# Two attentions and a mixture of experts: intermediate stacks stored as 128-row blocks, the second one's split moved into its projection

**Profiler page.** How to read it: one execution, slowest core, us unless ns; L and a number is a source line. 1 busy time by engine, 2 the same in 40 slices (tenths; PEclk the granted TensorE clock), 3 DMA queues, 4 the chain that set the end, 5 groups by cost and what they waited for, 6 DMA issues and landing times. The chain is left out here.

```text
span 1347.7 us, 23783 instructions
## 1 busy us (share of the span) xinstructions
PE 1043.8 (77%) x5894; PEld 741.8 (55%) x5895; DVE 825.3 (61%) x2258; ACT 564.6 (42%) x1143; POOL 655.2 (49%) x965
## 2 busy tenths in 40 slices
PE   4845999962997997289999998995688458999841
PEld 2524555531775765166656565653566247999720
DVE  7634677758564654499999999960323583333344
ACT  1224778853122121267766777760122203555400
POOL 3002333335562634067776777772642036666376
PEclk9986999985998989589999999997799758999955
DMA  5664644451544443325434434337796303445544
GB/s 155 187 200 124 190 107 114 108 127 42 164 151 142 160 148 143 120 85 135 148 107 130 134 108 141 105 125 205 204 263 197 110 0 111 132 132 130 107 127 120
DMA packets 177276, 183.25 MB, mean 136 GB/s; under 512 B 62914, under 2 KB 127201, under 8 KB 177218
## 3 DMA queue, kind: packets, MB, share of 16 engines
q1 hardware_dynamic: 157010, 150.79, 37.2%
q0 software_dynamic: 6048, 16.52, 5.4%
q10 hardware_dynamic: 14160, 15.26, 3.7%
HBM read 110.98 MB, written 71.40 MB: 135 GB/s over the span
## 5 line engine op out<-in xcount | busy, mean ns | idle before, releaser
L772 DVE CUSTOM_DVE_ANT_0 a_junk<-a_sc,keep_mask_qk 128x512 bf16<-128x512 f32 (+3 forms) x512 | 230.7, 487 | 78.5 <-PE a_sc L610 70.6
L575 POOL TENSOR_SCALAR_AFFINE_SELECT a_probs<-a_probs 128x128 f32<-128x128 f32 (+1 forms) x384 | 163.8, 431 | 216.4 <-ACT a_probs L732 215.0
L732 ACT ACTIVATE a_probs<-a_st 128x512 f32<-128x512 f32 (+1 forms) x384 | 193.8, 523 | 92.3 <-PE a_st L619 89.2
L626 PE MATMUL a_ob<-a_probs,a_vals 128*32 128x512 f32 (+7 forms) x1024 | 145.8, 461 | 3.2 <-POOL a_probs L575 2.4
L1087 POOL TENSOR_TENSOR rope_rot<-p_prod 128x512 f32<-128x512 f32 x64 | 81.1, 1285 | 119.0 <-DVE p_prod L1158 87.3
L609 PE MATMUL a_sc<-a_ka,a_qa 128*128 128x512 f32 (+3 forms) x256 | 88.4, 356 | 62.1 <-DVE a_km L787 30.5
L1705 POOL DMA_INDIRECT ex_xg<-an,ex_idc x78 | 79.6, 1020 | 58.7 <-POOL ex_idc L1702 42.9
L1385 PE MATMUL mx_op<-keep_ow,mx_oT 128*128 128x256 f32 x256 | 67.4, 422 | 34.1 <-POOL mx_oT L1405 32.7
L1777 DVE COPY ex_w<-keep_w 128x514 f32 x78 | 33.6, 431 | 95.7 <-ACT ex_hid L1761 93.3
L609 PEld LDWEIGHTS a_sc<-a_ka,a_qa 128*128 128x128 f32 x256 | 50.0, 195 | 73.5 <-issue 32.1
L619 PE MATMUL a_st<-a_qm,a_km 128*128 128x512 f32 (+3 forms) x256 | 86.7, 340 | 0.0
(11 more groups left out here) (259 smaller groups left out, 2362.1 us busy)
## 6 DMA issues: line engine op xcount, KB each, us to landing
ks<-rope_rot SPq DMA_DIRECT2D x56, 256.0 KB
qs<-rope_rot SPq DMA_DIRECT2D x56, 256.0 KB
o<-a_osb SPq DMA_DIRECT2D x48, 256.0 KB, 2.7
ye<-ex_y SPq DMA_DIRECT2D x78, 128.0 KB
vs<-rope_vout SPq DMA_DIRECT2D x16, 512.0 KB, 12.3
a_raw<-qs SPq DMA_DIRECT2D x64, 128.0 KB, 2.9
a_raw<-ks SPq DMA_DIRECT2D x64, 128.0 KB, 2.9
a_vals<-vs SPq DMA_DIRECT2D x16, 512.0 KB, 4.0
```

Of the source, the lines that this page charges most:

```text
L575: return pool.affine_select(out=cols, in_=cols, compare_op=ALU.is_ge, fill=0.0, base=0, pattern=[[0, cols.shape[1]], [1, P]], channel_mult ...
L626: mm = pe.matmul(ob[M * hh:M * hh + M, P * kb:S], vals[:, n % 2, kb, hq, :], probs[:, (4 * n + hq) % 8, KCOL[kb]:KCOL[kb] + KLEN[kb]], sta ...
L732: act.activation(probs[:, h % 8, lo:hi], st[:, lo:hi], ACT.Exp).then_inc(exp_done, 1)
L772: return dve.tensor_tensor_reduce(out=junk[:, qb, 0:n], in0=src, in1=c.mask_qk[:, S - n:S], scale=1.0, scalar=-3e38, op0=ALU.add, op1=ALU. ...
```

**Old kernel.**

| | before |
|---|---|
| median of 3 runs (range), us | 1350.73 (1347.58 to 1380.1) |
| profiled execution, us | 1349.38 |
| its span, us | 1347.7 |
| granted PE clock, mean | 0.879 |
| PE busy | 1043.8 us, 77% |
| DVE busy | 825.3 us, 61% |
| ACT busy | 564.6 us, 42% |
| POOL busy | 655.2 us, 49% |
| SP's DMA queue (q1) | 150.79 MB, 37.2% of 16 engines |

**Reference program.**

```python
def reference(x, ctx_1024, ...):                    # x, ctx: (4, 512, 256) float32
    x = x + xattn(layernorm(x), ctx_1024)           # 16 heads of 16, causal
    return x + ffn(layernorm(x))                    # below

# xattn: q = query @ wq + bq;  k, v from ctx;  softmax(q k^T / 4, causal) v @ wo + bo
def ffn(x):                                         # H = 16 heads of HD = 64, 31 experts, top 3
    xn = rmsnorm(x, gamma1)
    q, k, v = xn @ q_w + q_b, xn @ k_w + k_b, xn @ v_w + v_b      # (b, H, s, 64) each
    q, k = rope(q, theta), rope(k, theta)
    attn = softmax(where(causal, q k^T / 8, -inf))
    attn_out = (attn @ v) @ o_w + o_b + xn
    an = rmsnorm(attn_out, gamma2)
    shared = gelu(an @ sh_w1 + sh_b1) @ sh_w2 + sh_b2
    gates = top 3 of softmax(an @ router_w + router_b)
    routed = sum over the chosen experts of gate * (gelu(an @ re_w1 + re_b1) @ re_w2 + re_b2)
    return shared + routed + an + attn_out
```

**Change tried.**

- The scratch tensors of queries and keys become blocks of 128 rows: one store fills one contiguous block (128 x 512), and each head is gathered by its loads, rows of the parts interleaved over the partitions.
- The second projection makes the high part (ACT copy into a rounded format) and the low part (DVE subtraction) of each rotated half, and stores both: four stores of 256 KB a unit in place of two. The second attention loads the parts; one DVE copy and one ACT copy a head are left of its split. It has eight slots in place of four.
- The maxima are written in the rounded format by the reduction itself, and the copy after it goes.
- POOL starts its subtractions for the weights' low parts only after DVE has split the value bias.
- Buffers move: the products lie over the raw weights, residuals are allocated in the second projection, which now waits for their stores at its end.

```diff
-scratch("qs1", (B * H, SP1, S))
+scratch("qs1", (B * H // 8, 3, P, S))
-scratch("qs2", (B * H, D2, S))
+scratch("qs2", (QUADS, 2, 2, P, S))            # ks1, ks2 alike

 # project1, SP
-dst = (t["qs1"] if is_q else t["ks1"])[b * H + 8 * m:b * H + 8 * m + 8]
-parts = [(high, 0), (low, D1), (high, 2 * D1)] if is_q else [(high, 0), (high, D1), (low, 2 * D1)]
-for src, row in parts:
-    sp.dma_start(dst[:, row:row + D1, :], src[:, u % 4, :].bitcast(F32)).then_inc(stack_out[u % 4], 16)
+dst = (t["qs1"] if is_q else t["ks1"])[2 * b + m]
+for n, src in enumerate((high, low, high) if is_q else (high, high, low)):
+    sp.dma_start(dst[n], src[:, u % 4, :].bitcast(F32)).then_inc(stack_out[u % 4], 16)

 # project2, SP
-dst = t["ks2" if is_k else "qs2"][b * H + 4 * g:b * H + 4 * g + 4]
-for half in range(2):
-    sp.wait_ge(rotated, 2 * u + half + 1)
-    sp.dma_start(dst[:, 32 * half:32 * half + 32, :], rot[:, u % ROT, half, :]).then_inc(u_out[u % ROT], 16)
+def store_unit(u):                             # called one unit later than before
+    b, g, is_k = u // UNITS, u % UNITS // 2, u % 2
+    dst = t["ks2" if is_k else "qs2"][SB * b + g]
+    for part, (done, src) in enumerate(((rot_high, roth), (rot_low, rot))):
+        for half in range(2):
+            sp.wait_ge(done, 2 * u + half + 1)
+            sp.dma_start(dst[part, half], src[:, u % ROT, half, :].bitcast(F32)).then_inc(u_out[u % ROT], 16)

 # project2, ACT: called for unit u - 1, before the value half of unit u is copied
+def rotated_high(u):
+    if u >= ROT:
+        act.wait_ge(u_out[u % ROT], 64 * (u // ROT))
+    for half in range(2):
+        act.wait_ge(rotated, 2 * u + half + 1)
+        act.activation(roth[:, u % ROT, half, :], rot[:, u % ROT, half, :], ACT.Copy).then_inc(rot_high, 1)

 # project2, DVE: called for unit u - 1, after the products of unit u
+def rotated_low(u):
+    for half in range(2):
+        dve.wait_ge(rot_high, 2 * u + half + 1)
+        dve.tensor_sub(rot[:, u % ROT, half, :].bitcast(F32R), rot[:, u % ROT, half, :],
+                       roth[:, u % ROT, half, :].bitcast(F32)).then_inc(rot_low, 1)

 # project2, POOL
+pool.wait_ge(bias_set, 4)
 for i in range(3):
     low_weight(i)

 # attention, two=True
-SLOTS = 4 if two else 8
+SLOTS = 8
-sp.dma_start(raw[0:D2, r % 4, :], stacks_q[8 * it + r]).then_inc(loaded[r], 16)
-sp.dma_start(raw[D2:P, r % 4, :], stacks_k[8 * it + r]).then_inc(loaded[r], 16)
+ge(sp, st_done, it, 24, 3 * (r - SLOTS) + 3)
+head = slice(32 * (r % 4), 32 * (r % 4) + 32)
+quad_q, quad_k = stacks_q[2 * it + r // 4], stacks_k[2 * it + r // 4]
+for dst, src in ((qa[0:D2, r % SLOTS, :], quad_q[0]), (qa[D2:P, r % SLOTS, :], quad_q[1]),
+                 (ka[0:D2, r % SLOTS, :], quad_k[0]), (km[0:D2, r % SLOTS, :], quad_k[1])):
+    sp.dma_start(dst.bitcast(F32), interleaved(src[:, head, :])).then_inc(loaded[r], 16)
 # ACT's split
-act.activation(ka[0:D2, sl, :], raw[D2:P, r % 4, :], ACT.Copy).then_inc(split_act, 1)
 # DVE's split
-dve.tensor_copy(qa[0:D2, sl, :], q).then_inc(split_dve, 1)
-dve.tensor_copy(ka[D2:P, sl, :], k).then_inc(split_dve, 1)
-dve.tensor_sub(qa[D2:P, sl, :], q, qa[0:D2, sl, :].bitcast(F32)).then_inc(split_dve, 1)
-dve.tensor_sub(km[0:D2, sl, :], k, ka[D2:P, sl, :].bitcast(F32)).then_inc(split_dve, 1)
+dve.tensor_copy(ka[D2:P, sl, :], ka[0:D2, sl, :].bitcast(F32)).then_inc(split_dve, 1)
 # both attentions, DVE
-dve.tensor_copy(mxr[:, r % 2, :], mx[:, r % 2, :]).then_inc(maxed, 1)

+def interleaved(x):
+    return x.rearrange("t d n -> d t n")
```

More of the change, by code:

```diff
@@ L41 @@
 SP1 = 3 * D1
+JUNK = [0, P, 3 * P, 6 * P]
 KCOL = [0, 512, 1024, 896]
@@ L368, in attention @@
     PEELED = 2
-    NLOAD = 2 if two else 3
+    NLOAD = 4 if two else 3
     NV = 1 if two else SB
@@ L373, in attention @@
     KS = D2 if two else SP1
-    SLOTS = 4 if two else 8
+    SLOTS = 8
     OUTS = 2 if two else 1
     with a.stack:
-        raw = a.sb("raw", [P, 4, S]) if two else None
         qa = a.sb("qa", [P, SLOTS, S], F32R) if two else None
@@ L386, in attention @@
         probs = a.sb("probs", [P, 8, PCOLS])
-        junk = a.sb("junk", [P, SB, S], BF16)
-        mx = a.sb("mx", [P, 2, SB])
+        junk = a.sb("junk", [P, 10 * P], BF16)
         mxr = a.sb("mxr", [P, 2, SB], F32R)
@@ L392, in attention @@
         osb = a.sb("osb", [P, 2, S])
-        ssb = a.sb("ssb", [P, 2, S]) if two else None
+        ssb = a.sb("ssb", [P, S]) if two else None
         sc = [a.ps("sc0"), a.ps("sc1")]
@@ L405, in attention @@
         rows_set, masked, summed, split_dve, split_act = (a.sem(n) for n in ("rows_set", "masked", "summed", "split_dve", "split_act"))
-        set_up, scored, reduced, maxed, turned, row_set, st_done, exp_done = (a.sem(n) for n in (
-            "set_up", "scored", "reduced", "maxed", "turned", "row_set", "st_done", "exp_done"))
+        set_up, scored, reduced, turned, row_set, st_done, exp_done = (a.sem(n) for n in (
+            "set_up", "scored", "reduced", "turned", "row_set", "st_done", "exp_done"))
         pv_done, o_copied, s_copied = (a.sem(n) for n in ("pv_done", "o_copied", "s_copied"))
@@ L441, in load_stacks @@
                     if two:
[L443 to L446, removed]
-                        sp.dma_start(raw[0:D2, r % 4, :], stacks_q[8 * it + r]).then_inc(loaded[r], 16)
-                        sp.dma_start(raw[D2:P, r % 4, :], stacks_k[8 * it + r]).then_inc(loaded[r], 16)
+                        ge(sp, st_done, it, 24, 3 * (r - SLOTS) + 3)
[4 more added lines that the diff above has]
+                            sp.dma_start(dst.bitcast(F32), interleaved(src[:, head, :])).then_inc(loaded[r], 16)
                     else:
                         ge(sp, st_done, it, 24, 3 * (r - 8) + 3)
-                        sp.dma_start(qm[0:SP1, r, :].bitcast(F32), stacks_q[8 * it + r]).then_inc(loaded[r], 16)
-                        sp.dma_start(km[0:SP1, r, :].bitcast(F32), stacks_k[8 * it + r]).then_inc(loaded[r], 16)
+                        head = slice(D1 * r, D1 * r + D1)
+                        sp.dma_start(qm[0:SP1, r, :].bitcast(F32), interleaved(stacks_q[it][:, head, :])).then_inc(loaded[r], 16)
+                        sp.dma_start(km[0:SP1, r, :].bitcast(F32), interleaved(stacks_k[it][:, head, :])).then_inc(loaded[r], 16)
                         sp.dma_start(qm[KR:KR + 1, r, :].bitcast(F32), zero[:, :]).then_inc(loaded[r], 16)
@@ L476, in store_quad @@
                     ge(sp, o_copied, it, 2 * OUTS, n + 1)
-                    sp.dma_start(out_d[2 * OUTS * it + n], osb[:, n % 2, :]).then_inc(stored[n % 2], 16)
+                    quad = out_d[2 * OUTS * it + n]
+                    sp.dma_start(quad if two else quad.rearrange("h d n -> (h d) n"), osb[:, n % 2, :]).then_inc(stored[n % 2], 16)
                 if two:
                     ge(sp, s_copied, it, 2, j + 1)
-                    sp.dma_start(sums_d[2 * it + j], ssb[0:P:32, j % 2, :]).then_inc(s_stored[j % 2], 16)
+                    sp.dma_start(sums_d[2 * it + j], ssb[0:P:32, :]).then_inc(s_stored[j % 2], 16)
             def next_stage():
@@ L508, in inputs_stored @@
                     for i in range(4):
-                        sp.wait_ge(c.u_out[i], 32 * 2 * batches)
+                        sp.wait_ge(c.u_out[i], 64 * 2 * batches)
                     for i in range(2):
@@ L533, in _ @@
             if two:
-                for i in range(2):
-                    sp.wait_ge(c.resid_out[i], 16 * 2 * B // 2)
                 sp.dma_start(c.w1[:, :, DC * FF:], t["L0_ffn_re_b1"]).then_inc(c.w1_in, 16)
@@ L637, in step @@
                     if two:
-                        ge(pe, split_dve, it, 32, 4 * r + 4)
-                        ge(pe, split_act, it, 16, 2 * r + 2)
+                        pe.wait_ge(loaded[r], 16 * NLOAD * (it + 1))
+                        ge(pe, split_dve, it, 8, r + 1)
+                        ge(pe, split_act, it, 8, r + 1)
                     else:
@@ L690, in step @@
                 if mid:
-                    ge(pe, maxed, it, 8, r)
+                    ge(pe, reduced, it, 24, 3 * (r - 1) + 3)
                     ge(pe, row_set, it, 8, r - 1)
@@ L721, in split @@
                 act.wait_ge(loaded[r % 8], 16 * NLOAD * (it + r // 8 + 1))
-                ge(act, st_done, it, 24, 3 * (r - 4) + 3)
-                act.activation(ka[0:D2, sl, :], raw[D2:P, r % 4, :], ACT.Copy).then_inc(split_act, 1)
-                act.activation(qm[0:KR + 1, sl, :], raw[0:KR + 1, r % 4, :], ACT.Identity, scale=keep_q[0:KR + 1, 0:1])\
+                act.activation(qm[0:KR + 1, sl, :], qa[0:KR + 1, sl, :].bitcast(F32), ACT.Identity, scale=keep_q[0:KR + 1, 0:1])\
                    .then_inc(split_act, 1)
@@ L758, in step @@
                         n = n // 2
-                        ge(act, s_stored[n % 2], it, 16, 16 * (n // 2))
-                        act.activation(ssb[:, n % 2, :], sums[:, :], ACT.Copy).then_inc(s_copied, 1)
```

(60 more changed lines are left out.)

**After the run.** The edit saved 3.4% of the run time.

| | before | after |
|---|---|---|
| median of 10 runs (range), us | 1364.7 (1347.58 to 1380.1) | 1311.29 (1304.52 to 1315.21) |
| ratio of fast runs, 95% interval | | 0.9656 (0.9611 to 0.9702) |
| profiled execution, us | 1349.38 | 1307.5 |
| its span, us | 1347.7 | 1305.7 |
| granted PE clock, mean | 0.879 | 0.887 |

The kernel before was timed again beside the changed one; the ratio leaves out three of its ten executions, the ones over 1370 us, in which the chip was in a slower state that some executions fall into. The change is 3.4% faster; the two profiled executions are 42.0 us apart.

A forecast was written before the change was run, and what follows sets the result against it. The prediction took SyncE's queue to set the second projection's pace and VectorE to limit the second attention. Savings of 9 + 15 + 12 + 20 + 4 = 60 us gave 1290 us, range 1255 to 1332.

The forecast's parts named there:

- The second attention: Second attention: VectorE limits at 5.2 us a head; 2.5 us of its work goes, TensorE becomes the limit, 20 us less.
- its start: Start of the second attention: stays as it is, wider memsets against fewer splits.
- the first projection: First projection: 48 stores at 0.25 us less each are 12 us, of which 9 us were counted.
- the first attention: First attention: loses the copy of the maxima, 4 us less.
- the units of the second projection: Second projection: 32 units fall from 6.3 us to about 5.8 us each, 15 us less.
- the early bias split: Takes a cast of 16.6 us out of VectorE's way at the start, where TensorE waits for normalised rows: 12 us less.
- Stores in 128-row blocks: Both projections: one run of 128 rows should spread over all sixteen DMA engines, 0.9 us a store.
- the copy of the maxima: Copy after the maxima's reduction, dropped in both attentions; its loss was to save 4 us in the first.
- the forecast's own sum for VectorE: Second projection, per unit: four products of 0.745 us, two subtractions of about 0.7, 1.2 of side work: 5.6 us.
- the queue's 5.8: Second projection, SyncE's queue per unit: 4 x 0.9 for parts, 1.2 for half a value store, 1.0 for residual stores.

**Why the prediction was right, and where its terms were off.**

The forecast was 60 us less, from 1350.73 to 1290; the change took 3.4%, and the two profiled executions are 42 us apart (span 1347.7 to 1305.7). The total, 1311.29 us, was within its range of 1255 to 1332, but that was partly luck: the terms were off in both directions, and most of the errors cancelled. The second attention (41 us for 20), its start (9 for nothing) and the first projection (17 for 9) brought more than forecast; the first attention (26 us lost for 4 gained), the units of the second projection (9.9 lost for 15 gained) and the early bias split (5.1 for 12) brought less. Another 5.9 us lie in stages whose code did not change.

**Main cause.** The second attention was limited by VectorE and is now limited by TensorE. TensorE was busy 54.7 to 55.6 of 60 us in it and is busy all 60; the stage shrank from 362.8 to 321.9 us. With VectorE's work alone put back (three more operations of 64 x 512 a head, results unused), it took 360.3 us and the kernel 1355.28 us. The forecast named this mechanism and put 20 us on it; it was 41. The step that was mis-sized is the one from TensorE's idle time to the gain. The idle time was read rightly, 17.6 us over 42 heads or 27 over 64; the windows give the same, 19 us in 240. But the forecast took only 20 of the 27, and all of it went. TensorE's busy time fell too, from 4.82 to 4.72 us a head. Together a head takes 4.72 us (53 heads in 250 us) instead of 5.24 (42 in 220), which is 33 us over 64 heads. Part of the rest is the start of the stage, which the forecast did not count: TensorE did 139 matmuls in its first 38 us before and 168 in its first 34 after, with the granted clock at 0.73 and 0.83.

**Stores in 128-row blocks.** The forecast read from the queue that a store's time follows its number of outer blocks: 2.5 us for four heads, 1.15 for eight. It foresaw 0.9 us for one run of 128 rows. Right in kind; the store now holds the queue 0.33 to 0.75 us, and the first projection gained 17 us, not 9. The Trainium skill, "DMA: Bandwidth & Descriptors", section "Why a DMA increments its semaphore by 16 and not by 1", says that a DMA uses the largest number of engines up to 16 that divides the slowest dimension of both sides. That gives 4, 8 and 16 engines here. By that rule the trace agrees in kind: 2.5, 1.15 and 0.33 to 0.75 us fall as the engines grow in number, though no row here shows which engines a store used.

**First attention, the step that failed.** The forecast looked at the stores and took the loads as free: "4 us less" for the copy of the maxima. The stage became 26 us longer (177.2 to 203.2). Gathering a head's rows from the blocks makes each stack load hold SyncE's queue 0.57 us where it was 0.37, and with the longer issues this queue set the pace, 3.2 us a head. Its wait view alone does not tell: from 150 to 290 us the queue waits for nobody, but neither did it before the change. Two runs do. With the stacks stored by head again the attention took 174.8 us and the kernel 1301.07. With the blocks kept and one issue of 0.58 us a head taken off the queue (the zero row set by VectorE) it took 172.5 us and the kernel 1280.06. The copy of the maxima was worth 2.4 us at most: with the stacks stored by head and the copy left out the attention took 174.8 us, 177.2 before. VectorE was not the limit there, busy 43.8 of 60 us.

**Second projection, second miss.** It was to fall by 15 us over its units and rose by 9.9. The queue did come free, as foreseen. But the new subtraction was priced at 0.7 us, from one with half its partitions in another stage, and takes 1.23 us beside GpSimd's rotation, 34 us more over 64 of them. With 1.23 the forecast's own sum for VectorE gives 6.7 us a unit instead of 5.6, above the queue's 5.8; the stage took 6.4. Without the subtractions, the same bytes stored, first to last rotation took 164.9 us instead of 199.2, and 25 less than the 189.8 before the change, which is what the freed queue gave where no subtraction stood in the way. The timeline of the changed kernel shows how the two meet (start us, us; another subtraction runs from 544.13):

```profile
544.29 1.71 POOL L1100 TENSOR_TENSOR rope_rot<-rope_wqkv 128x512 f32<-128x512 f32 x1
...
544.80 1.75 DVE L1179 TENSOR_TENSOR rope_rot<-rope_rot,rope_roth 128x512 fp32r<-128x512 f32 x1
```

The rotation takes 1.71 us instead of 1.3, about what is left of the subtraction before it longer; this subtraction is issued at 544.80, lasts 1.75 us, and ends 0.55 us after the rotation, little less than its own 0.68.

The Trainium skill, "SBUF — State Buffer", section "Who interferes with whom", says that a VectorE instruction with two SBUF inputs and a GpSimd instruction that reads SBUF exclude each other for the whole instruction. The trace agrees in kind: the same subtraction takes 0.678 us at its shortest and 1.781 at its longest.

**Early bias split.** Splitting the value bias before GpSimd starts its long subtractions was to bring 12 us; 5.1 came. The cast of 16.55 us did become 2.5. But the wait only moved: GpSimd's long subtractions now run while VectorE works on tiny vectors, and two of those were held until one of them ended. Timeline of the changed kernel:

```profile
318.05 8.96 POOL L1105 TENSOR_TENSOR rope_km<-rope_wqkv,rope_qm 128x2048 fp32r<-128x2048 f32 x2 [1.16 <-DVE p_bvp L1186]
...
323.13 3.89 DVE L832 TENSOR_TENSOR p_r<-p_r 128x4 f32<-128x4 f32 x1
326.96 4.49 POOL L1105 TENSOR_TENSOR p_wl<-rope_wqkv,p_wh 128x2048 fp32r<-128x2048 f32 x1
327.06 4.42 DVE L834 TENSOR_TENSOR p_r<-p_r 128x4 f32<-128x4 f32 x1
...
331.51 0.17 DVE L836 TENSOR_SCALAR p_r<-p_r 128x4 f32<-128x4 f32 x1
```

The second and third subtraction of 2048 columns end at 327.0 and 331.4, and with each of them ends one of the two instructions with four columns, which take 0.16 us later on. That is 8 us of waiting in place of the 14 that the cast lost.

**Start of the second attention.** Forecast unchanged, it came 9.0 us sooner after the last rotation. From the last rotation's start to the first load's issue there were 15.0 us before and 8.3 after: the queue used to end the stage with a backlog of stores, the last issued at 546.5 us, 11 us after the last rotation's start.

**What to carry to other kernels.**

Give a store one long run of rows (128 here, in place of 4 or 8 outer blocks), and read from the queue's own timeline what each issue costs; then price the loads on the other side by the same view, since a layout that helps the writer can slow the reader. The number and length of the issues on one queue can limit a stage though the DMA engines are busy 40% of the time; the sure test is to take one issue off it, for the queue's wait view showed nothing both when it cost 26 us and before. Before two-input VectorE work moves into a stage, look at what GpSimd does there. When an engine is relieved, count all the idle time of the next one, not most of it, and count the start of the stage apart.

**What was not expected of the hardware.**

- Two VectorE operations on 128 x 4 elements took 3.89 and 4.42 us beside a GpSimd subtraction of 4.49 us, and 0.16 us without one.
- A gathered load of 16 groups of three rows, the three 128 rows apart, holds SyncE's queue 0.57 us, one of 48 neighbouring rows 0.37, for the same 96 KB. Which property of the pattern costs the time was not tried; the zero row's load beside it also went from 0.50 to 0.58 with its code unchanged.
- With the second projection's subtractions left out, the DMA engines moved 319 GB/s, mostly stores of 128 rows of 2 KB, while TensorE stayed 99% busy.
